# The order of work in the first layer's pipeline: recurrence, gate, ReLUs and norms rearranged

## The chip, the cores and the metric

One core of a Trainium2 chip runs the whole program. It has five engines with a queue of their own each: TensorE (PE in the rows, its weight loads PEld), VectorE (DVE), ScalarE (ACT), GpSimd (POOL) and SyncE (SP, which starts transfers). An engine works off its queue in order and waits for others by semaphores. The metric is the time of one execution in microseconds.

## The reference, cut to what matters

The program is two layers of a transformer-like network on 2 sequences of 2048 tokens with 256 channels. The change touches only the mixing block of the first layer:

```
h   = layernorm(x) * (1 + ca) + sa           # first norm, with the modulation rows
x   = ln(h, ln0);  h = ln(x, ln1)            # second and third norm
k, v, sr = Wk(mix(h)), Wv(mix(h)), sigmoid(Wr(mix(h)))
att = wkv(w, time_first, k, v)               # a recurrence over the tokens
x   = x + Wo(sr * att);  h2 = ln(x, ln2)     # residual and residual norm
kf  = square(relu(Wfk(mix(h2))))             # hidden layer, 1024 wide
out = x + sigmoid(Wfr(mix(h2))) * Wfv(kf)    # gate and back projection
x   = x_in + ga * out
```

`mix` blends each token with the one before it.

## The kernel before

The function `phase_mix` cuts the 4096 tokens into 8 chunks of 512 (`NK` = 8, four tiles of 128 tokens, `CT` = 4). A chunk passes five stages, and a loop of 12 turns (t = 0 to 11) is written out on every engine; in turn t chunk t is in the first stage, t-1 in the second and so on, so that turns 4 to 7 have all five stages and turns 8 to 11 run empty from the front. Nothing schedules: the order on each engine is the order in which the turn's calls are written, and semaphores carry the results over.

On VectorE a turn has these steps:

- `wkv_open(t-2, h)` (L682 to L690): for one half h of the channels, the maxima and the four exponents of the recurrence, written to `ex`. It sets `ex_ready`.
- `norm_first(t)` and `norm_second(t)` (L333 to L356): three norms of a new chunk. Each takes the statistics, hands the variance to GpSimd, which raises it to the power -1/2 (`root`, L326 and L328), and applies the result. The last apply, L356, sets `n3_ready`.
- `squares(t-4, half)` (L736): the square of half of the hidden layer `kf`, after its ReLUs.
- `wkv_sums` (L695 to L704) and `wkv_close` (L709 to L711): the sums of the recurrence with the exponentials that ScalarE made, and the division. Between them ScalarE inverts the denominators that L701 leaves (`inverse`).
- `residual(t-3)` (L718, L333, L338, L356): adds the output projection, takes the statistics and applies the norm; L356 waits for GpSimd's root.
- `mix_in(t-3)` (L729): the blend for the hidden layer.
- `gated(t-4)` (L742 to L747): multiplies by the back projection in PSUM, tile by tile, then adds and stores to `x0`.

On TensorE a turn has `hidden` (L497, eight outputs in two halves of four), `out_project` (L487), `project` (L476, for keys, values and receptance), `receptance` (L507), the transposes `turn_c` and `turn_n` (L204), and at the end `back` (L517), the back projection. The rows count two matmuls for each that the code writes. `back` has two PSUM slots (`j % 2` of `pO`), so that its tiles 2 and 3 wait until VectorE has read tiles 0 and 1 (`o_read`). The slots of `hidden`'s output `pF` are also two; an output waits until ScalarE's ReLU of the one two before has been done (`fk_free`).

On ScalarE a turn starts with `weights(t-2, 0)` (L551 loads the activation table, L552 makes the exponentials), which waits for `ex_ready`; then come the ReLUs of the first half (`relus`, L563), the copies of the projected keys (`projected`, L578), `inverse` (L556, L558), the ReLUs of the second half, the sigmoid of the gate (L570), the transposed chunks (`turned_2`, `turned_h`) and the second half's `weights`.

In turn 0 VectorE also blends the three projection weights (L768), between the first and the second norm; TensorE waits for that (`mixed`) before anything else.

## Time and profile before

| | |
|---|---|
| time, median of 3 runs | 3187.8 us (3186.88 to 3189.84) |
| time of the profiled execution | 3183.83 us |
| its span, first to last instruction | 3182.0 us |
| TensorE matmul busy over the span | 2514.7 us (79%) |
| VectorE busy | 1937.8 us (61%) |
| ScalarE busy | 1338.8 us (42%) |
| GpSimd busy | 105.9 us (3%) |
| mean granted TensorE clock | 0.895 of full speed |
| the changed block | from 38.64 us, its first transfer, to 718.8 us |

The profile is of one execution; times in it are counted from the first instruction. Busy shares are means over very different stages: only 680 of the 3182 us belong to the block that is changed, and the rest of the program is the same instructions before and after. So the shares of the whole say little here, and the views below are cut to the block.

### The profile page before, as it was taken

How to read it: one execution, taken by the hardware profiler on the slowest of the kernel's cores; microseconds unless marked ns; L12 is line 12 of the kernel's file. 1: busy time of each engine (PE TensorE's matmuls, PEld its weight loads, DVE VectorE, ACT ScalarE, POOL GpSimd, SP SyncE). 2: the span in 40 equal slices, each digit the busy share in tenths (PEclk: the TensorE clock that was granted, in tenths of full speed). 3: DMA queues.
4: the chain of work that ended last, by engine and by line, in shares of the span. 5: the costliest groups of instructions: out<-in, count | busy, mean ns of one | idle time of the engine just before them, and what ended most of it. 6: DMA issues, size and time to landing. Idle time of an engine off the chain costs nothing. (4 is left out here: it accounts for less than half of the span.)

```text
span 3182.0 us, 49679 instructions
## 1 busy us (share of the span) xinstructions
PE 2514.7 (79%) x14847; PEld 1397.9 (44%) x14847; DVE 1937.8 (61%) x4213; ACT 1338.8 (42%) x2966; POOL 105.9 (3%) x263
## 2 busy tenths in 40 slices
PE   5678787694988748999999999984478887668786
PEld 2234444462656422434433344433345555445554
DVE  4787776633122538888788887827644569962323
ACT  2343433323231432666566666661245554412222
POOL 1100000000000000000000000001000000000000
PEclk7889998896999966999999999997689989878998
DMA  3000000001000132011111100000000000000000
GB/s 107 20 7 14 14 7 7 7 14 40 1 0 0 63 122 58 25 30 32 33 25 31 39 24 22 2 22 14 0 1 1 1 1 1 1 30 1 27 0 26
DMA packets 76474, 69.20 MB, mean 22 GB/s; under 512 B 18454, under 2 KB 74006, under 8 KB 76230
## 3 DMA queue, kind: packets, MB, share of 16 engines
q1 hardware_dynamic: 72966, 64.47, 6.8%
q8 instruction: 117, 1.92, 0.2%
q10 hardware_dynamic: 3264, 1.77, 0.2%
q14 instruction: 127, 1.04, 0.1%
HBM read 48.72 MB, written 16.78 MB: 21 GB/s over the span
## 5 line engine op out<-in xcount | busy, mean ns | idle before, releaser
L1387 DVE TENSOR_REDUCE att_mx<-att_MX 128x1 f32<-128x512 f32 (+3 forms) x1280 | 704.8, 604 | 142.1 <-DVEq L1385 113.6
L1374 ACT ACTIVATE att_Pr<-att_ST 128x512 f32<-128x512 f32 (+3 forms) x1280 | 581.3, 541 | 296.4 <-ACTq L1373 279.8
L1256 PE MATMUL att_MX<-att_K,att_Q 48*128 48x512 bf16 (+3 forms) x1280 | 345.2, 361 | 77.2 <-PEq L1255 67.4
L1280 PE MATMUL att_ST<-att_Q,att_K 51*128 51x512 bf16 (+7 forms) x2560 | 337.8, 347 | 9.6 <-PEq L1278 8.0
L1300 PE MATMUL att_OV<-att_Pr,att_Vg 128*32 128x512 f32 (+3 forms) x2560 | 302.6, 545 | 0.1
L1256 PEld LDWEIGHTS att_MX<-att_K,att_Q 48*128 48x128 bf16 x1280 | 99.4, 94 | 389.2 <-issue 369.5
L497 PE MATMUL mix_pF<-mix_xm,cmw_Wfk 128*128 128x512 f32 x256 | 133.2, 676 | 66.9 <-ACT mix_kf L563 59.7
L1280 PEld LDWEIGHTS att_ST<-att_Q,att_K 51*128 51x128 bf16 (+1 forms) x2560 | 140.2, 94 | 93.1 <-issue 45.6
L517 PE MATMUL mix_pO<-cmw_Wfv,mix_kf 128*128 128x256 f32 x512 | 125.7, 408 | 30.3 <-DVE mix_sg L742 23.4
L925 PE MATMUL ffn_pF<-ffn_fT,ffn_w1T 128*128 128x512 f32 x256 | 117.0, 613 | 17.4 <-PEq L923 17.4
L517 PEld LDWEIGHTS mix_pO<-cmw_Wfv,mix_kf 128*128 128x128 f32 x512 | 104.3, 206 | 50.4 <-DVE mix_sg L742 26.2
L497 PEld LDWEIGHTS mix_pF<-mix_xm,cmw_Wfk 128*128 128x128 f32 x256 | 55.1, 219 | 138.1 <-ACT mix_kf L563 65.5
L964 DVE TENSOR_TENSOR ffn_o<-ffn_pO,ffn_b 128x256 f32<-128x256 f32 x32 | 13.6, 424 | 163.3 <-DVEq L963 163.3
L941 PE MATMUL ffn_pO<-ffn_w2T,ffn_g 128*128 128x256 f32 x512 | 111.7, 379 | 0.0
L1956 ACT ACTIVATE lgt_Pr<-lgt_pS,lgt_mx 128x128 f32<-128x128 f32 x256 | 90.1, 379 | 45.0 <-ACTq L1954 45.0
L941 PEld LDWEIGHTS ffn_pO<-ffn_w2T,ffn_g 128*128 128x128 f32 x512 | 96.8, 190 | 13.3 <-issue 0.5
L476 PE MATMUL mix_pK<-mix_hT,mix_Wb 128*128 128x512 f32 x192 | 100.3, 604 | 0.0
L1644 PE MATMUL rts_pA<-rts_Wo,rts_aT 128*128 128x256 f32 x128 | 47.4, 550 | 62.4 <-PEq L1640 62.4
L1264 PE MATMUL att_MX<-att_above,att_pick 64*128 64x128 bf16 x1024 | 95.5, 223 | 0.0
L1916 PE MATMUL lgt_pu<-lgt_xT,lgw_Wq 128*128 128x512 f32 x128 | 73.1, 725 | 25.9 <-PEq L1908 25.9
L2512 DVE TENSOR_REDUCE hvy_mx<-hvy_pu 128x1 f32<-128x512 f32 x32 | 22.0, 688 | 116.0 <-DVEq L2511 116.0
L2316 PE MATMUL hvy_pu<-xn,hvy_G 128*128 x384 | 87.9, 393 | 0.0
(328 smaller groups left out, 4080.4 us busy)
## 6 DMA issues: line engine op xcount, KB each, us to landing
qk_pieces<-qkv_piece SPq DMA_DIRECT2D x48, 256.0 KB, 2.6
att_Q<-qk_pieces SPq DMA_DIRECT2D x384, 32.0 KB, 1.8
att_K<-qk_pieces SPq DMA_DIRECT2D x336, 32.0 KB, 1.8
mix_xin<-in_x SPq DMA_DIRECT2D x8, 512.0 KB
mix_xres<-in_x SPq DMA_DIRECT2D x8, 512.0 KB, 3.7
out<-x SPq DMA_DIRECT2D x8, 512.0 KB, 2.9
mod_wmod<-in_L_wmod SPq DMA_DIRECT2D x2, 1536.0 KB, 8.2
ffw_w<-in_w SPq DMA_DIRECT2D x2, 1024.0 KB, 6.6
```

What stands on the lines that cost most here:

```text
L476: mm = pe.matmul(pK[:, o], W[shift][n][:, q, o * P:(o + 1) * P], hT[:, s, q, 1 - shift:CH + 1 - shift], start=(q == shift == 0), stop=(q = ...
L497: mm = pe.matmul(pF[:, o % 2], Wfk[:, q, o * P:(o + 1) * P], xm[:, 0, q], start=(q == 0), stop=(q == KD - 1))
L517: mm = pe.matmul(pO[:, j % 2, 0:D], kf[:, q, j * P:(j + 1) * P], Wfv[:, q], start=(q == 0), stop=(q == KH - 1))
L925: mm = pe.matmul(pF[:, m % 4], w1T[:, k, m * P:(m + 1) * P], fT[:, s, k], start=(k == 0), stop=(k == KD - 1))
L941: mm = pe.matmul(pO[:, j % 2, 0:D], g[:, s, k, j * P:(j + 1) * P], w2T[:, k], start=(k == 0), stop=(k == KH - 1))
L1256: mm = pe.matmul(MX[:, (u[0] + half) % 3, 0:cols], Q[k, 0, mxg[1], c, p, rr * P:(rr + 1) * P], K[k, 0, mxg[1], w, p, 0:cols], start=True, ...
L1264: mm = pe.matmul(MX[:, (u[0] + half) % 3, rr * P:(rr + 1) * P], pick[k, part], above2[k, part], start=False, stop=(part == 1))
L1280: mm = pe.matmul(ST[:, 2 * p + half, r0:], K[k, part, eg[1], n // CT, p, n % CT * P:(n % CT + 1) * P], Q[k, part, eg[1], c, p, r0:], start ...
L1300: mm = pe.matmul(OV[32 * h:32 * h + 32, r0:], Vg[:, eg[1], n, h], Pr[:, e % 2, h, r0:], start=(e == HEADS_AT[c]), stop=(e == ENDS[c]), til ...
L1374: act.activation(Pr[:, e % 2, 2 * half + p, r0:], ST[:, 2 * p + half, r0:], ACT.Exp).then_inc(p_ready, 1)
L1387: return dve.tensor_reduce(mx[:, c % 2, half, p, rr, w:w + 1], MX[:, (u[0] - 1) % 3, 0:cols], AX.X, ALU.max)
L1956: last = act.activation(Pr[:, w % 2, h], pS[:, w % 2, h], ACT.Exp, bias=mx[:, w % 2, h:h + 1], accum_out=den[:, w % 2, h:h + 1])
```

## The change

Five things are rearranged; the instructions stay the same but for the gate's multiplication.

- `wkv_open` of the first half is called one turn earlier, at the end of the turn behind `wkv_close(t-2, 1)` and ahead of `gated`, instead of at the start of the next turn.
- ScalarE does the first half's ReLUs ahead of `weights` at the start of the turn.
- `back` writes all four tiles into the four slots of `pA` in one piece, and `gated` multiplies them in one instruction of 1024 columns; `o_read` and `back_done` now count chunks.
- Statistics and apply are split: the third norm's apply (`norm_third`) stands behind `squares(t-4, 1)`, and the residual's apply (`residual_norm`) behind `wkv_close(t-2, 0)`.
- In turn 0 the blend of the weights moves behind the third norm, and TensorE waits for it only at the first projection.

```diff
                 def project(k, n):
                     if n == 0:
                         pe.wait_ge(hT_ready, k + 1)
+                        if k == 0:
+                            pe.wait_ge(mixed, 1)
...
-                def back(k, j):
-                    if j == 0:
-                        pe.wait_ge(sg_ready, k + 1)
-                        pe.wait_ge(kf_ready, 2 * k + 2)
-                    if j >= 2:
-                        pe.wait_ge(o_read, CT * k + j - 1)
-                    for q in range(KH):
-                        mm = pe.matmul(pO[:, j % 2, 0:D], kf[:, q, j * P:(j + 1) * P], Wfv[:, q], start=(q == 0), stop=(q == KH - 1))
+                def back(k):
+                    pe.wait_ge(sg_ready, k + 1)
+                    pe.wait_ge(kf_ready, 2 * k + 2)
+                    for j in range(CT):
+                        for q in range(KH):
+                            mm = pe.matmul(pA[:, j], kf[:, q, j * P:(j + 1) * P], Wfv[:, q], start=(q == 0), stop=(q == KH - 1))
                     mm.then_inc(back_done, 1)
...
                 for t in range(NK + STAGES - 1):
+                    if live(t - 4):
+                        relus(t - 4, 0)
                     if live(t - 2):
                         weights(t - 2, 0)
-                    if live(t - 4):
-                        relus(t - 4, 0)
...
                 def gated(k):
-                    for j in range(CT):
-                        dve.wait_ge(back_done, CT * k + j + 1)
-                        dve.tensor_tensor(sg[:, j], sg[:, j], pO[:, j % 2, 0:D], ALU.mult).then_inc(o_read, 1)
+                    dve.wait_ge(back_done, k + 1)
+                    dve.tensor_tensor(sg[:], sg[:], pA, ALU.mult).then_inc(o_read, 1)
...
                     if live(t - 2):
                         wkv_close(t - 2, 0)
+                    if live(t - 3):
+                        residual_norm(t - 3)
+                    if live(t - 2):
                         wkv_open(t - 2, 1)
+                    if live(t):
+                        norm_second(t)
                     if live(t - 4):
                         squares(t - 4, 1)
                     if live(t):
-                        norm_second(t)
+                        norm_third(t)
...
                     if live(t - 2):
                         wkv_close(t - 2, 1)
+                    if live(t - 1):
+                        wkv_open(t - 1, 0)
                     if live(t - 4):
                         gated(t - 4)
```

How the queues then stand, from the two built programs. First VectorE at the end of the first full turn, before: the end of the recurrence (L709 to L711), the gate (L742 to L747), and then the next turn with the opening (L682 to L690) and the first norm.

```order
L711 SCALAR_TENSOR_TENSOR mix_yc<-mix_ex 128x512
L742 TENSOR_TENSOR mix_sg<-mix_sg,mix_pO 128x256 x4
L745 TENSOR_TENSOR mix_sg<-mix_sg,mix_x 128x1024
L746 TENSOR_TENSOR mix_sg<-mix_sg,rows 128x1024
L747 TENSOR_TENSOR x<-mix_sg,mix_xres 128x1024
L682 COPY mix_st<-mix_carry 128x3
L683 SCALAR_TENSOR_TENSOR mix_st<-kvw_uw,mix_st,mix_kv 128x512
L685 SCALAR_TENSOR_TENSOR mix_ex<-mix_st,kvw_uw 128x512
```

The same place of the changed program, where the lines have shifted by a few.

```order
L712 SCALAR_TENSOR_TENSOR mix_yc<-mix_ex 128x512
L683 COPY mix_st<-mix_carry 128x3
L684 SCALAR_TENSOR_TENSOR mix_st<-kvw_uw,mix_st,mix_kv 128x512
L686 SCALAR_TENSOR_TENSOR mix_ex<-mix_st,kvw_uw 128x512
L688 SCALAR_TENSOR_TENSOR mix_pm<-mix_kv,kvw_uw,mix_st 128x512
L689 TENSOR_TENSOR mix_ex<-mix_kv,mix_st 128x512
L690 TENSOR_TENSOR mix_ex<-mix_st,mix_pm 128x512
L691 SCALAR_TENSOR_TENSOR mix_ex<-mix_kv,kvw_uw,mix_pm 128x512
L744 TENSOR_TENSOR mix_sg<-mix_sg,mix_pO 128x1024
```

The seven instructions of the opening have moved ahead of the gate, and four multiplications have become one.

VectorE in the middle of the same kind of turn, before: the opening's last instruction, the second square, then the second and third norm.

```order
L690 SCALAR_TENSOR_TENSOR mix_ex<-mix_kv,kvw_uw,mix_pm 128x512
L736 TENSOR_TENSOR mix_kf<-mix_kf 128x2048
L346 SCALAR_TENSOR_TENSOR x<-mix_w,mix_nmv,mix_ln 128x256 x4
L350 SCALAR_TENSOR_TENSOR x<-x,mix_nrs,mix_ln 128x256 x4
L333 BN_STATS mix_nst<-x 128x6 x4
L338 BN_AGGR mix_nmv<-mix_nst 128x2 x4
L356 TENSOR_SCALAR mix_w<-x,mix_nmv,mix_nrs 128x256 x4
L695 TENSOR_TENSOR mix_kv<-mix_ex,mix_kv 128x512
```

And now:

```order
L691 SCALAR_TENSOR_TENSOR mix_ex<-mix_kv,kvw_uw,mix_pm 128x512
L346 SCALAR_TENSOR_TENSOR x<-mix_w,mix_nmv,mix_ln 128x256 x4
L350 SCALAR_TENSOR_TENSOR x<-x,mix_nrs,mix_ln 128x256 x4
L333 BN_STATS mix_nst<-x 128x6 x4
L338 BN_AGGR mix_nmv<-mix_nst 128x2 x4
L739 TENSOR_TENSOR mix_kf<-mix_kf 128x2048
L356 TENSOR_SCALAR mix_w<-x,mix_nmv,mix_nrs 128x256 x4
L696 TENSOR_TENSOR mix_kv<-mix_ex,mix_kv 128x512
```

The square (L739) now stands between the third norm's statistics and its apply.

Third, ScalarE at the start of a full turn, before: table load and exponentials, four ReLUs, two copies.

```order
L551 ACT_TABLE_LOAD
L552 ACTIVATE mix_ex<-mix_ex 128x2048
L563 ACTIVATE mix_kf<-mix_pF 128x512 x4
L578 ACTIVATE mix_kv<-mix_pK 128x512 x2
L556 ACTIVATE mix_ex<-mix_ex 128x512
```

And now:

```order
L561 ACTIVATE mix_kf<-mix_pF 128x512 x4
L549 ACT_TABLE_LOAD
L550 ACTIVATE mix_ex<-mix_ex 128x2048
L576 ACTIVATE mix_kv<-mix_pK 128x512 x2
L554 ACTIVATE mix_ex<-mix_ex 128x512
```

The four ReLUs no longer stand behind the exponentials.

## Rows read from the trace of the kernel before

**Rows 1.** Windows: turns 4-7, 8-9, 10-11; busy us (instructions), then clock.
```profile
core 0: us, PE busy (x) PEld busy (x) DVE busy (x) ACT busy (x) POOL busy (x), PEclk, DMA share, GB/s
197.70:505.80 308.10, 249.08 (x774) 148.23 (x772) 230.84 (x440) 114.09 (x147) 20.27 (x32) 0.91 0.04 11
505.80:649.90 144.10, 107.36 (x323) 66.20 (x324) 89.23 (x133) 47.76 (x61) 2.54 (x4) 0.85 0.03 8
649.90:718.80 68.90, 62.63 (x238) 44.01 (x236) 26.85 (x36) 15.79 (x24) 1.27 (x2) 1.00 0.05 16
```
**Rows 2.** Timeline, VectorE, turn 6: start, length, line, operands, [idle before <-releaser].
```profile
351.72 0.16 DVE L682 COPY mix_st<-mix_carry 128x3 f32<-128x3 f32 x1
...
366.62 2.29 DVE L736 TENSOR_TENSOR mix_kf<-mix_kf 128x2048 f32<-128x2048 f32 x1 [2.13 <-ACTq L564]
...
374.31 0.69 DVE L701 TENSOR_TENSOR mix_ex<-mix_ex 128x512 f32<-128x512 f32 x1
...
381.57 1.38 DVE L356 TENSOR_SCALAR mix_n<-mix_x,mix_cmv,mix_crs 128x256 f32<-128x256 f32 x4 [1.61 <-POOL mix_crs L328]
382.87 0.69 DVE L709 TENSOR_TENSOR mix_ex<-mix_ex 128x512 f32<-128x512 f32 x1
...
385.40 0.17 DVE L682 COPY mix_st<-mix_carry 128x3 f32<-128x3 f32 x1
...
399.89 1.38 DVE L356 TENSOR_SCALAR mix_w<-x,mix_nmv,mix_nrs 128x256 f32<-128x256 f32 x4 [1.54 <-POOL mix_nrs L328]
...
420.20 0.42 DVE L742 TENSOR_TENSOR mix_sg<-mix_sg,mix_pO 128x256 f32<-128x256 f32 x1 [5.17 <-PE mix_pO L517]
423.66 0.42 DVE L742 TENSOR_TENSOR mix_sg<-mix_sg,mix_pO 128x256 f32<-128x256 f32 x1 [3.03 <-PE mix_pO L517]
...
428.06 0.16 DVE L682 COPY mix_st<-mix_carry 128x3 f32<-128x3 f32 x1
```
**Rows 3.** Timeline, TensorE, turn 6.
```profile
360.75 5.17 PE L497 MATMUL mix_pF<-mix_xm,cmw_Wfk 128*128 128x512 f32 x8 [10.03 <-ACT mix_kf L563]
...
376.08 7.03 PE L497 MATMUL mix_pF<-mix_xm,cmw_Wfk 128*128 128x512 f32 x16
382.94 3.62 PE L507 MATMUL mix_pO<-cmw_Wfr,mix_xm 128*128 128x256 f32 x16
...
414.76 8.86 PE L517 MATMUL mix_pO<-cmw_Wfv,mix_kf 128*128 128x256 f32 x32 [4.04 <-DVE mix_sg L742]
```
**Rows 4.** Timeline, ScalarE, start of turn 6.
```profile
357.01 1.28 ACT L551 ACT_TABLE_LOAD   x1 [23.38 <-DVE mix_ex L690]
358.30 1.91 ACT L552 ACTIVATE mix_ex<-mix_ex 128x2048 f32<-128x2048 f32 x1
```
**Rows 5.** Timeline, GpSimd and VectorE, where a root starts in turns 2 and 6.
```profile
103.00 0.78 POOL L326 TENSOR_SCALAR mix_nrs<-mix_nmv 128x4 f32<-128x4 f32 x1 [4.58 <-DVE mix_nmv L338]
103.00 0.69 DVE L695 TENSOR_TENSOR mix_kv<-mix_ex,mix_kv 128x512 f32<-128x512 f32 x1
...
358.92 0.23 POOL L326 TENSOR_SCALAR mix_nrs<-mix_nmv 128x4 f32<-128x4 f32 x1 [35.40 <-DVE mix_nmv L338]
358.92 1.67 DVE L346 SCALAR_TENSOR_TENSOR mix_w<-mix_xin,mix_nmv,rows 128x256 f32<-128x256 f32 x4
```
**Rows 6.** Timeline, VectorE and TensorE, turns 0 to 2.
```profile
50.63 0.61 DVE L768 TENSOR_SCALAR mix_Wb<-kvw_Wk,mix_omt 128x256 f32<-128x256 f32 x2 [0.53 <-issue]
...
62.78 1.94 PE L204 MATMUL mix_pT<-ident,mix_w 128*128 128x128 f32 x8 [28.16 <-DVE mix_w L356]
...
89.81 0.17 DVE L682 COPY mix_st<-mix_carry 128x3 f32<-128x3 f32 x1 [9.34 <-ACTq L580]
```
**Rows 7.** Waits of VectorE, turns 8 and 9: us in total, times, longest.
```profile
DVE mix_kf L736 <- ACTq L564: 22.0, 2, 11.1
DVE mix_sg L742 <- PE mix_pO L517: 14.9, 4, 5.4
DVE mix_kv L695 <- ACT mix_ex L552: 4.9, 2, 2.5
```

More of the change, by code:

```diff
@@ L483, in out_project @@
                     if k >= 2:
-                        pe.wait_ge(o_read, CT * (k - 1))
+                        pe.wait_ge(o_read, k - 1)
                     for j in range(CT):
@@ L503, in receptance @@
                     else:
-                        pe.wait_ge(o_read, CT * k)
+                        pe.wait_ge(o_read, k)
                     for j in range(CT):
@@ L521, in _ @@
                 cmw.wait(pe)
-                pe.wait_ge(mixed, 1)
                 for t in range(NK + STAGES - 1):
@@ L542, in _ @@
                     if live(t - 4):
-                        for j in range(CT):
-                            back(t - 4, j)
+                        back(t - 4)
             @block.scalar
@@ L675, in norm_second, with norm_third @@
                     nn.stats(dve, c, lambda j: x0[:, at + j])
+                def norm_third(k):
+                    at = tile0(k)
                     nn.apply(dve, lambda j: w[:, j], lambda j: x0[:, at + j]).then_inc(n3_ready, 1)
@@ L719, in residual, with residual_norm @@
                     cn.stats(dve, c, lambda j: x1[:, k % 2, j], a_read)
+                def residual_norm(k):
                     if k:
@@ L739, in gated @@
                     s, at = chunk(k)[1], tile0(k)
-                    for j in range(CT):
-                        dve.wait_ge(back_done, CT * k + j + 1)
-                        dve.tensor_tensor(sg[:, j], sg[:, j], pO[:, j % 2, 0:D], ALU.mult).then_inc(o_read, 1)
+                    dve.wait_ge(back_done, k + 1)
+                    dve.tensor_tensor(sg[:], sg[:], pA, ALU.mult).then_inc(o_read, 1)
                     dve.drain()
@@ L759, in _ @@
                 for t in range(NK + STAGES - 1):
-                    if live(t - 2):
-                        wkv_open(t - 2, 0)
                     if live(t):
                         norm_first(t)
-                    if t == 0:
-                        for b, share in ((1, omt), (0, tm)):
-                            for n in range(3):
-                                for q in range(KD):
-                                    dve.tensor_scalar(W[b][n][:, q], raw[n][:, q], share[:, n, q:q + 1], None, ALU.mult)
-                            dve.drain()
-                        dve.sem_inc(mixed, 1)
                     if live(t - 4):
@@ L782, in _ @@
                     if live(t):
-                        norm_second(t)
+                        norm_third(t)
+                    if t == 0:
+                        for b, share in ((1, omt), (0, tm)):
+                            for n in range(3):
+                                for q in range(KD):
+                                    dve.tensor_scalar(W[b][n][:, q], raw[n][:, q], share[:, n, q:q + 1], None, ALU.mult)
+                            dve.drain()
+                        dve.sem_inc(mixed, 1)
                     if live(t - 2):
```

## The prediction

> **What bounds the kernel now.** I read the block's windows first. Turns 4 to 7, in which all five stages run, take 308.1 us; VectorE is busy for 230.8 of them, TensorE for 249.1 at a granted clock of 0.91 [rows 1]. Neither is full, so something passes to and fro. VectorE's timeline says what: turn 6 lasts from 351.72 to 428.06, 76.3 us, and in it VectorE waits 2.13 for the first ReLUs, 1.61 and 1.54 for GpSimd's roots, 5.17 and 3.03 for the back projection, 13.5 in all [rows 2]. Everything between is back to back, so VectorE's queue is the path, and each of these waits is paid. TensorE has longer ones, 10.03 for a ReLU and 4.04 for VectorE to read a slot [rows 3], but both come from VectorE: the ReLU stands behind exponentials for which ScalarE idles 23.38 us, until the opening is done [rows 4], and the slot is read when VectorE gets to its gate. In turns 8 and 9 the norms are gone and the wait for ReLUs alone is 22.0, that for the back projection 14.9 [rows 7].
>
> **The change, part by part.** Turns 4 to 7 first, VectorE's own sum, with zero at the gate's multiplication.
>
> *Early opening and back in one piece.* The opening takes 5.3 (351.72 to 357.01 [rows 2, 4]). It now fills the time in which the back projection runs. TensorE's back projection takes 13.7: 64 matmuls of 256 columns, where sixteen of 512 take 6.9 from their start to the next step's (376.08 to 382.94 [rows 3]). The two waits of 8.2 go if it is done when VectorE arrives; I test that below. The wider multiplication moves the same columns; I set its saving to zero.
>
> *ReLUs first.* The first ReLUs then follow their matmuls, 7.7 after the back projection (6.9 and one ReLU, which I estimate at 0.6, a third of the exponential four times as wide, 1.91 [rows 4]). VectorE wants them after the gate, 5.2 (423.66 to 428.06 and 0.8 for the wider multiplication), and the first norm, 7.5 (357.0 to the start of the wait at 364.5 [rows 2]): at 12.7. The wait of 2.13 goes. What is late next is the exponentials, now behind the ReLUs: 7.7 + 1.28 + 1.91 = 10.9, wanted at 12.7 + 2.2 = 14.9. Covered by 4 us here; not in turns 8 and 9, below.
>
> *Norms split.* The residual's root now runs beside the close, which takes 2.5 (382.87 to 385.40 [rows 2]); the wait of 1.61 goes. The third norm's root runs beside the square, and here the trace warns: a root started together with a tensor_tensor (L695) had its first instruction last 0.78, just past that one's 0.69, instead of 0.23 as beside the scalar_tensor_tensor of the first norm [rows 5]. The square is a tensor_tensor of 2.29 us, so GpSimd would start only behind it and the apply would still wait. Bounds: wait gone (0) or kept (1.54). I take 1.4, by L695, the nearest row. The close begins with one 0.69 tensor_tensor alone; its root is then about 0.55 late and still covered.
>
> The Trainium skill, "SBUF — State Buffer", section "Who interferes with whom", says that a VectorE instruction with two SBUF inputs and a GpSimd instruction that reads SBUF shut each other out for the whole instruction. L695 and L326 agree. L346 also has two SBUF inputs, and L326 beside it stayed at 0.23, so here the rule goes further than the row. By the rule the close's three instructions would all hold GpSimd up and the residual's wait would stay: a rival below.
>
> VectorE's turn is then 76.3 - 13.5 + 1.4 = 64.2.
>
> *Does TensorE keep up?* A turn holds five steps of sixteen 512-wide matmuls (two hidden halves, three projections), 34.3; output projection and receptance, 3.4 each; back, 13.7; two transposes, 0.9 each at full clock (half of 1.94 [rows 6], which was at the lower one): 56.6. Its one forced stop is in the hidden layer's second half: ScalarE does those ReLUs behind the inverse, which waits for the denominators. VectorE has them at 5.2 + (375.00 - 351.72 - 5.3 - 2.13) = 21.1 [rows 2]; inverse and one ReLU make it 23.0. Then 3.4 hidden, 3.4 receptance, 0.9 and 0.9 transposes, two projections 13.8, back 13.7, and some 2 for ScalarE's copies: 61.1. If the clock falls in the stop it costs about 2 more (32 matmuls in 8.86 after 4.04 idle, where 6.9 is full pace; eight in 5.17 after 10.03, where 3.4 is [rows 3]): 63.1. Both are under 64.2, so the back projection is read without a wait, with 1 to 3 us to spare. Transposing the new chunk needs the third norm, which ends 18.3 before VectorE's turn does (sums, blend and close, from 401.3 to the gate at some 414.3, 5.17 and two multiplications ahead of 420.20 [rows 2], and the opening), at 45.9; TensorE comes to it at 46 to 48. So a turn is 64.3, and four save 308.2 - 257.2 = 51.0.
>
> *Start.* The blend is six overlapping pairs, the first of 0.61 [rows 6], and two drains: some 3.5. It no longer stands ahead of the second norm, nor does its 0.53 of idle; the transposition at 62.78 comes 3.9 earlier. The blend now runs beside that transposition and ScalarE's copy, some 3.6, so TensorE's new wait holds nothing up. The keys are ready 3.9 earlier; VectorE waits 9.34 for them [rows 6], so the 3.5 it now does there are covered. Turn 3 saves one residual root, 1.6. Together 5.5.
>
> *Turns 8 and 9* took 144.1 [rows 1]; 5.3 of opening have moved into turn 7, so 138.8 are to be compared. From one back projection's end to the next: turn 8 is TensorE's own, 56.6 less one transpose and 1.8 of stops, 57.5. In turn 9 the projections are gone, 35.1 of matmuls remain, and TensorE meets VectorE twice. It comes to the ReLU stop at 13.7 (6.9 + 3.4 + 3.4); the denominators are at 10.9 (exponentials, late by about 1) + 6.2 = 17.1, the ReLU at 19.0: 5.3 idle. The second square is ready at 17.1 + 8.8 + 5.3 + 2.2 = 33.4, where 8.8 is 375.00 to 385.40 less 1.61 [rows 2]; TensorE wants it some 4 earlier. With 2 of low clock each, 35.1 + 5.3 + 4 + 4 = 48.4, say 49. Saving: 138.8 - 106.5 = 32.3.
>
> *Turns 10 and 11* ran at full clock, TensorE 62.63 busy of 68.9 [rows 1]: nothing to take. The last gate loses 0.8, since its first three quarters no longer run under the back projection.
>
> *At zero:* no transfer moves; the input loads hang on the first norm's and the gate's end as before. `out_project` now waits for one reading of the gate, over 5 us before it comes. Behind VectorE's wait for the back projection stands the next first norm, which was there before too.
>
> **Sum.** 5.5 + 51.0 + 32.3 - 0.8 = 88.0. From the profiled 3183.8 (span 3182.0) that is 3095.8; the median of the runs shown lies 4.0 above it: **3099.8**.
>
> **Rivals.**
> - *TensorE sets the turn.* If its stops let the clock fall more often than once a turn, by 2 us each, or ScalarE's copies come later, it passes 64.3. At 68 a turn: 36.2 in turns 4 to 7 and about 30 in 8 and 9, 71 in all, 3117. For it: only 1 to 3 us to spare, and the clock was 0.85 in turns 8 and 9. Against: 1.00 in turns 10 and 11, where TensorE has short stops only [rows 1].
> - *The close hides no root either*, if its two scalar_tensor_tensors hold GpSimd up as L695 does: some 1.4 stay in the turns 3 to 7 where VectorE leads, about 7: 3107. Against: L346 [rows 5]. This is how the Trainium skill's rule above would have it.
> - *Both roots hidden and the clock full:* 62.9 a turn, turn 9 at 45: 98 saved, 3090.
> - *The change does not do what it says at the gate:* if the back projection only starts when VectorE has closed, one piece of 13.7 against 5.3 of cover leaves 8.4, what was there before. Then turns 4 to 7 save four times 3.7, 8 and 9 the ReLU wait less the new ones, about 17: 37 in all, 3151. Against: what back needs (the sigmoid and the second square, at about 43) is there long before.
> - *Slower.* TensorE held at 1.2 GHz through the dense turns, with fewer rests than now. A turn would be twice 56.6, 113 against 76.3; four cost 147, turn 8 about 40 more: 3370. It decides below a mean clock of 56.6/76.3 = 0.74. Against: 0.91, 0.85 and 1.00 [rows 1]; it fell after idle, not after work.
>
> **How the numbers follow.** A difference under 0.2%, 6.4 us, is about what a measurement can't tell from no change. Chances: the forecast 0.58 (3090 to 3110), TensorE sets the turn 0.18, the close's root 0.10, both hidden 0.08, gate as before 0.04, slower 0.02. The likeliest gives 3100. The range must take in the third, fourth and most of the second: 3086 to 3124, leaving out some 0.15. Every case but the last is faster: 0.97; within 0.2% 0.01, slower 0.02.
>
> **What would show it.** Turns 4 to 7 of about 64 us, VectorE's wait for the back projection and for first ReLUs near zero, its wait behind the residual's root gone and behind the third norm's at about 1.4; TensorE without the 10.03 and 4.04, with a stop of 2 to 6 ahead of the second half's ReLUs; the clock above 0.95 there; the keys of chunk 0 some 4 us earlier. I am wrong if a wait for the back projection of more than 2 us is left in each turn, if turns 8 and 9 together take over 115, or if the rest of the program does not simply shift.

## The result, and the profile after

| | before | after | ratio (95% interval) |
|---|---|---|---|
| median beside each other | 3188.8 us, 3186.9 to 3193.0 | 3107.9 us, 3103.7 to 3111.1 (4 runs) | 0.9744 (0.9727 to 0.9761) |
| median, a second measurement | 3186.3 us, 3183.3 to 3193.6 (9 runs) | 3101.3 us, 3098.3 to 3108.4 (5 runs) | 0.9734 (0.9718 to 0.9749) |
| profiled execution | 3183.8 us, span 3182.0 | 3111.1 us, span 3109.3 | |
| the block, first transfer to last gate | 38.64 to 718.75: 680.1 us | 37.99 to 631.43: 593.4 us | |

The changed kernel is 2.6% faster; 3099.8 was forecast. In the block 86.7 us are gone, where the forecast said 88.0.

These are the windows of the profile after. The first row runs from turn 4's first norm (197.0) to turn 7's last gate, the next are turns 8 and 9, turns 10 and 11, and the program behind the block.

```profile
core 0: us, PE busy (x) PEld busy (x) DVE busy (x) ACT busy (x) POOL busy (x), PEclk, DMA share, GB/s
197.00:454.80 257.80, 237.83 (x771) 142.59 (x770) 230.00 (x429) 114.85 (x148) 40.52 (x32) 0.97 0.04 13
454.80:563.20 108.40, 96.99 (x321) 62.09 (x320) 83.99 (x120) 47.03 (x60) 4.58 (x4) 0.94 0.03 10
563.20:631.40 68.20, 61.55 (x236) 43.71 (x234) 26.07 (x30) 15.68 (x24) 1.27 (x2) 0.98 0.06 16
631.40:3109.00 2477.60, 2006.47 (x13231) 1095.10 (x13231) 1464.72 (x3302) 1101.08 (x2639) 61.45 (x191) 0.89 0.07 22
```

Against [rows 1], VectorE is busy for as long as before (230.0 of 230.8 us) in a stretch that is 50 us shorter, so what has gone is waiting. TensorE's busy time fell as its clock rose, from 249.1 at 0.91 to 237.8 at 0.97. The last row ends the span; its 2477.6 stand against 2463.3 before (3182.0 less 718.7), for the same number of matmuls. That was not forecast and is taken up below.

VectorE's timeline of turn 6 (326.4 to 391.0; columns start, duration, line, operation, tile, count, and in brackets the idle time with what ended it) answers to [rows 2]:

```profile
334.00 2.29 DVE L739 TENSOR_TENSOR mix_kf<-mix_kf 128x2048 f32<-128x2048 f32 x1
...
350.03 1.38 DVE L356 TENSOR_SCALAR mix_n<-mix_x,mix_cmv,mix_crs 128x256 f32<-128x256 f32 x4 [0.23 <-DVEq L107]
...
365.77 1.38 DVE L356 TENSOR_SCALAR mix_w<-x,mix_nmv,mix_nrs 128x256 f32<-128x256 f32 x4 [1.31 <-POOL mix_nrs L328]
...
385.72 1.21 DVE L744 TENSOR_TENSOR mix_sg<-mix_sg,mix_pO 128x1024 f32<-128x1024 f32 x1
```

No bracket stands at the square (it waited 2.13 for the ReLUs) nor at the gate (5.17 and 3.03 for the back projection). The residual's apply (mix_n) waits only for VectorE's own drain. One wait is left, the 1.31 behind the third norm's root.

TensorE in the same turn, which answers to [rows 3]:

```profile
344.25 5.40 PE L499 MATMUL mix_pF<-mix_xm,cmw_Wfk 128*128 128x512 f32 x8 [3.79 <-ACT mix_kf L561]
...
370.17 13.98 PE L517 MATMUL mix_pO<-cmw_Wfv,mix_kf 128*128 128x256 f32 x64
383.99 7.03 PE L499 MATMUL mix_pF<-mix_xm,cmw_Wfk 128*128 128x512 f32 x16
```

The back projection is one piece of 14.0 and ends at about 384.0, 1.7 before VectorE's gate asks for it; that is the whole margin. The stop of 10.03, in the hidden layer's first half, is gone. One of 3.79 has come in the second half, where there was none; after it eight matmuls take 5.40, where the eight ahead of it take 3.59.

GpSimd's roots in that turn, beside the square, beside the close, and beside the second square:

```profile
334.00 2.38 POOL L326 TENSOR_SCALAR mix_nrs<-mix_nmv 128x4 f32<-128x4 f32 x1 [4.25 <-DVE mix_nmv L338]
...
347.43 0.78 POOL L326 TENSOR_SCALAR mix_crs<-mix_cmv 128x4 f32<-128x4 f32 x1 [9.63 <-DVE mix_cmv L338]
348.36 1.51 POOL L328 TENSOR_TENSOR mix_crs<-mix_crs,mix_cpower 128x4 f32<-128x4 f32 x1
...
362.17 2.38 POOL L326 TENSOR_SCALAR mix_nrs<-mix_nmv 128x4 f32<-128x4 f32 x1 [12.31 <-DVE mix_nmv L338]
364.70 1.04 POOL L328 TENSOR_TENSOR mix_nrs<-mix_nrs,mix_npower 128x4 f32<-128x4 f32 x1
```

An instruction of 0.23 lasts 2.38 beside the square of 2.29, and GpSimd's second instruction starts only then. Beside the close (0.69 each) the first lasts 0.78 and the second 1.51 instead of 1.04: late, but done at 349.87, just before the apply.

The waits of turns 8 and 9, VectorE's first and TensorE's second (us in total, times, longest), answer to [rows 7]:

```profile
DVE mix_kv L696 <- ACT mix_ex L550: 7.9, 4, 3.2
DVE mix_kf L739 <- ACTq L562: 4.5, 2, 2.3
DVE mix_sg L744 <- PE mix_pO L517: 2.2, 2, 1.2
```

```profile
PE mix_pF L499 <- ACT mix_kf L561: 5.1, 1, 5.1
PE mix_pO L517 <- DVE mix_kf L739: 4.8, 1, 4.8
```

22.0 and 14.9 have become 4.5 and 2.2, while the exponentials (L550), now behind the ReLUs, cost 7.9 instead of 4.9.

At the start the first copy of the opening (to be held against [rows 6]):

```profile
85.50 0.17 DVE L683 COPY mix_st<-mix_carry 128x3 f32<-128x3 f32 x1 [7.37 <-ACTq L578]
```

It comes 4.3 us earlier, 3.7 if counted from the first transfer, and still waits for the keys.

### The profile page after: what moved, and what is told of

Read it like the earlier page. It is cut to its first block and busy times, and to the rows that moved or that the text cites. A ratio compares the mean times of both kernels' runs of the same rounds, so it can differ in the third digit from the quotient of the medians.

```text
span 3109.3 us, 49655 instructions
## 1 busy us (share of the span) xinstructions
PE 2516.3 (81%) x14847; PEld 1399.0 (45%) x14847; DVE 1937.6 (62%) x4189; ACT 1341.3 (43%) x2966; POOL 129.0 (4%) x263
## 3 DMA queue, kind: packets, MB, share of 16 engines
q14 instruction: 128, 1.04, 0.1%
## 5 line engine op out<-in xcount | busy, mean ns | idle before, releaser
L499 PE MATMUL mix_pF<-mix_xm,cmw_Wfk 128*128 128x512 f32 x256 | 126.2, 648 | 25.3 <-ACT mix_kf L561 19.2
L517 PE MATMUL mix_pO<-cmw_Wfv,mix_kf 128*128 128x256 f32 x512 | 115.1, 387 | 6.2 <-DVE mix_kf L739 4.8
L561 ACT ACTIVATE mix_kf<-mix_pF 128x512 f32<-128x512 f32 x64 | 37.6, 595 | 141.1 <-PE mix_pF L499 141.1
```

Of the source, the lines that this page charges most:

```text
L499: mm = pe.matmul(pF[:, o % 2], Wfk[:, q, o * P:(o + 1) * P], xm[:, 0, q], start=(q == 0), stop=(q == KD - 1))
L517: mm = pe.matmul(pA[:, j], kf[:, q, j * P:(j + 1) * P], Wfv[:, q], start=(q == 0), stop=(q == KH - 1))
```

## The experiments

"Block" is from the first transfer to the end of the last gate, and a turn from one gate's end to the next; both are read from the profile of each kernel. The program behind the block is the same in all kernels here.

| kernel | block us | turns 5, 6, 7 | turns 8, 9, 10 | behind the block | time us |
|---|---|---|---|---|---|
| before | 680.1 | 77.5, 76.3, 77.8 | 72.0, 72.0, 36.4 | 2463.3 | 3183.8 |
| before again | 681.3 | 76.0, 77.2, 78.9 | 71.9, 71.9, 36.5 | 2463.3 | 3186.1 |
| after | 593.4 | 64.8, 64.6, 63.8 | 57.7, 50.7, 35.8 | 2477.9 | 3111.1 |
| after again | 591.6 | 64.4, 64.3, 64.2 | 57.7, 49.9, 35.1 | 2469.4 | 3101.3 |
| opening late | 606.1 | 69.2, 68.3, 68.3 | 59.8, 53.2, 34.9 | 2465.4 | 3112.8 |
| exponentials first | 592.3 | 64.8, 64.6, 63.3 | 58.4, 49.2, 34.9 | 2472.2 | 3105.8 |
| norms in one piece | 599.0 | 66.3, 66.1, 65.7 | 54.8, 50.9, 35.7 | 2475.5 | 3115.7 |
| back in two slots | 646.6 | 74.3, 72.7, 73.9 | 65.8, 58.5, 36.4 | 2473.0 | 3160.1 |
| square with a column | 589.9 | 64.2, 64.2, 64.2 | 56.4, 50.9, 33.7 | 2471.9 | 3102.6 |
| blend beside the root | 591.7 | 64.4, 64.4, 64.0 | 56.6, 50.2, 35.8 | 2467.0 | 3100.0 |
| second ReLUs first | 594.2 | 64.5, 64.6, 63.2 | 58.9, 50.4, 35.8 | 2463.8 | 3098.4 |
| square in four | 586.2 | 63.6, 63.3, 63.2 | 56.3, 50.9, 33.7 | 2468.4 | 3095.1 |
| square in four, second ReLUs first | 591.1 | 63.6, 63.3, 63.3 | 59.1, 50.4, 35.8 | 2469.2 | 3100.6 |
| blend beside the root, second ReLUs first | 592.5 | 64.4, 63.8, 64.0 | 59.0, 49.3, 35.8 | 2475.2 | 3108.8 |

The time is that of the profiled execution. What lies behind the block differs by up to 15 us from one execution to the next, so edits worth a few us are judged by the block.

### Undoing one part each

**The opening at the start of the next turn.**

```diff
                 for t in range(NK + STAGES - 1):
+                    if live(t - 2):
+                        wkv_open(t - 2, 0)
                     if live(t):
...
-                    if live(t - 1):
-                        wkv_open(t - 1, 0)
```

> The changed kernel with one part undone: the recurrence of the first half is opened at the start of the next turn again, behind the gate. The block (first transfer to last store) took 593.4 us in the changed kernel's profile, 680.1 before. Theory: the opening's 5.3 us are cover for the back projection, and the denominators, on which the hidden layer's second half hangs, come 5.3 later behind each gate; a turn 4 to 7 then takes about 67.5 instead of 64.5, with 2 to 4 of wait for the back projection, turns 8 and 9 together about 5 more: block +18, total near 3126. Rival: VectorE paces the turn whatever the place of the opening, because TensorE has room: block +0 to +3, no wait for the back projection.

Measured: median 3116.6 us, ratio to before 0.9784 (0.9767 to 0.9801); block 12.7 longer. VectorE's waits from 200 to 480:

```profile
DVE mix_sg L744 <- PE mix_pO L517: 16.5, 4, 5.0
```

The wait for the back projection is back, 4.1 a turn, so the early opening does hide it. Before, it was 8.2 a turn, so with the four slots half of it is gone even without the early opening. The 12.7 is less than expected: turns 5 to 9 cost 17.2 more, but turn 4's gate comes 3.6 earlier, as no opening lies ahead of it. The waits of turns 8 and 9 here show something else:

```profile
DVE mix_kv L696 <- ACT mix_ex L550: 7.4, 4, 3.7
DVE mix_sg L744 <- PE mix_pO L517: 6.8, 1, 6.8
DVE mix_ex L710 <- ACT mix_ex L556: 1.7, 1, 1.7
```

No wait for ReLUs is among them, nor is one in turns 5 to 7, where before had 8.4 in all, besides the 22.0 of [rows 7]. With the opening late, the new order of the ReLUs removes their wait by itself.

**Exponentials ahead of the first ReLUs again.**

```diff
+                    if live(t - 2):
+                        weights(t - 2, 0)
                     if live(t - 4):
                         relus(t - 4, 0)
-                    if live(t - 2):
-                        weights(t - 2, 0)
```

> The changed kernel with one part undone: ScalarE makes the exponentials ahead of the first half's ReLUs again. Theory: once the opening stands a turn earlier, the exponentials' input is ready before the back projection ends, so the ReLUs are held up by about 1 to 3 us only, inside TensorE's slack: block within 2 us of 593.4 (a little less is possible in turns 8 and 9, where VectorE waits for the exponentials), total within noise of the changed kernel. Rival: the order of the ReLUs is what removed the 10 us wait of TensorE in each turn and the 11 us of VectorE in turns 8 and 9: block +20 or more.

Measured: median 3106.2 us, ratio 0.9747 (0.9731 to 0.9763); block 1.1 shorter, which is within what two profiles of one kernel differ by (593.4 and 591.6). VectorE's wait for ReLUs is nought in turns 5 to 7 and 5.2 in turns 8 and 9. Once the opening is early, the exponentials' input is there when the ReLUs' is, and their order is worth nothing. Turns 8 and 9 take 107.6 with the old order, 108.4 and 107.6 with the new.

**Statistics and apply in one piece.**

```diff
                     if live(t - 3):
                         residual(t - 3)
+                        residual_norm(t - 3)
                     if live(t - 2):
                         wkv_close(t - 2, 0)
-                    if live(t - 3):
-                        residual_norm(t - 3)
...
-                    if live(t):
-                        norm_second(t)
                     if live(t - 4):
                         squares(t - 4, 1)
                     if live(t):
+                        norm_second(t)
                         norm_third(t)
```

> The changed kernel with one part undone: both norms applied right behind their statistics again, and the second square ahead of the second norm. Theory: VectorE paces turns 3 to 7 and pays 1.4 to 1.6 more for the residual's root and 0.2 more for the third norm's, whose wait the split did not remove (1.31 measured beside the square): about 1.8 in each of five turns, block +8 to +9. Rival: TensorE has become the bound, and VectorE's waits of 1.5 vanish in its slack: block +0 to +3.

Measured: median 3110.6 us, ratio 0.9747 (0.9723 to 0.9770); block 5.6 longer, less than the 8 to 9 expected. VectorE's waits from 200 to 465:

```profile
DVE mix_n L356 <- POOL mix_crs L328: 6.5, 4, 1.6
DVE mix_w L356 <- POOL mix_nrs L328: 6.2, 4, 1.5
```

Turns 5 to 7 lengthen by 1.5 to 1.9, which is the residual's root: that half of the split works. The third norm's wait is 1.5 with the root unsplit and 1.3 with it split: that half hides next to nothing. Turn 8 is 2.9 shorter unsplit, and that is why the block lost less. TensorE needs 57.69 in both kernels, from the start of its next hidden layer to the same place a turn later (449.35 to 507.04, and 456.24 to 513.93 unsplit). But unsplit it is that much further ahead: VectorE's turn 7 ends 8.4 after that start instead of 5.5.

**The back projection tile by tile in two slots.**

```diff
                     for j in range(CT):
+                        if j >= 2:
+                            pe.wait_ge(o_read, CT * k + j - 1)
                         for q in range(KH):
-                            mm = pe.matmul(pA[:, j], kf[:, q, j * P:(j + 1) * P], Wfv[:, q], start=(q == 0), stop=(q == KH - 1))
-                    mm.then_inc(back_done, 1)
+                            mm = pe.matmul(pO[:, j % 2, 0:D], kf[:, q, j * P:(j + 1) * P], Wfv[:, q], start=(q == 0), stop=(q == KH - 1))
+                        mm.then_inc(back_done, 1)
...
-                    dve.wait_ge(back_done, k + 1)
-                    dve.tensor_tensor(sg[:], sg[:], pA, ALU.mult).then_inc(o_read, 1)
+                    for j in range(CT):
+                        dve.wait_ge(back_done, CT * k + j + 1)
+                        dve.tensor_tensor(sg[:, j], sg[:, j], pO[:, j % 2, 0:D], ALU.mult).then_inc(o_read, 1)
```

Two other waits for `o_read` count tiles again to match.

> The changed kernel with one part undone: back projection in two slots again, the gate tile by tile. Theory: with two slots the second half of the back projection can't start before VectorE reaches the gate, so its 6.9 us and a low clock behind the stop lie bare in every turn, as the 5.2 and 3.0 did before: about 8 in each of turns 4 to 9, less 0.8 at the end, block +40 to +48, total near 3152. Rival: the early opening alone covers the back projection, and the four slots are worth little: block +10 or less.

Measured: median 3155.9 us, ratio 0.9896 (0.9880 to 0.9913); block 53.1 longer, more than expected. TensorE's and VectorE's waits from 200 to 500:

```profile
PE mix_pO L519 <- DVE mix_sg L747: 39.1, 4, 10.1
```

```profile
DVE mix_sg L747 <- PE mix_pO L519: 34.6, 8, 6.2
```

With two slots the back projection stops half-way until VectorE reads, and VectorE is then in the opening: the stop of 4.04 in [rows 3] grows to 10.1, and the second half is late for VectorE by 6.0 and 3.0, where it was 5.2 and 3.0 before. At the gate the early opening pays only together with the four slots.

### The wait that is left

Two things were open: what holds GpSimd up beside the square, and whether VectorE's 1.3 is worth anything.

**The square as a scalar_tensor_tensor with a column of ones**, the kind of L346, beside which the root ran freely in [rows 5].

```diff
-                    dve.tensor_tensor(part, part, part, ALU.mult).then_inc(kf_ready, 1)
+                    dve.scalar_tensor_tensor(part, part, one[:, 0:1], part, ALU.mult, ALU.mult).then_inc(kf_ready, 1)
```

`one` is a column of ones that VectorE writes ahead of the turns.

> The changed kernel with the square of the hidden layer made by a scalar_tensor_tensor whose scalar is a column of ones, in place of a tensor_tensor; the result is the same. Theory, from the rows of the first norm: this form with a column as its scalar does not hold GpSimd off, so the root's first instruction beside the second square takes 0.23 instead of 2.38, VectorE's wait of 1.31 for it goes, and turns 4 to 7 are 1 to 1.3 shorter unless TensorE binds: block -3 to -5. Rival: every VectorE instruction with two inputs in SBUF holds GpSimd off: 2.4 and the wait of 1.3 stay, block within 0.5.

Measured: one execution, 3102.6 us; block 589.9. All instructions of VectorE and GpSimd from 363.0 to 366.4:

```profile
363.08 0.23 POOL L326 TENSOR_SCALAR mix_nrs<-mix_nmv 128x4 f32<-128x4 f32 x1 [12.30 <-DVE mix_nmv L338]
363.08 2.35 DVE L740 SCALAR_TENSOR_TENSOR mix_kf<-mix_kf,mix_one 128x2048 f32<-128x2048 f32 x1
363.45 2.88 POOL L328 TENSOR_TENSOR mix_nrs<-mix_nrs,mix_npower 128x4 f32<-128x4 f32 x1
366.37 1.38 DVE L356 TENSOR_SCALAR mix_w<-x,mix_nmv,mix_nrs 128x256 f32<-128x256 f32 x4 [0.93 <-POOL mix_nrs L328]
```

The first instruction gets in, the second is held until the square has ended (365.43) and finishes 0.9 after it; VectorE waits 0.93 instead of 1.31. So a scalar_tensor_tensor with a column holds GpSimd up as well. The theory that the kind of instruction decides falls, and with it that reading of L346. The block is 1.7 and 3.5 shorter than in the two profiles of after, which looks like the 3 to 5 of the theory; but turns 5 to 7 stay at 64.2, and the difference lies in turns 8 to 10 (141.0 against 144.2 and 142.7).

**The square in four pieces.**

```diff
-                    part = kf[:, HALF * half:HALF * half + HALF]
-                    dve.tensor_tensor(part, part, part, ALU.mult).then_inc(kf_ready, 1)
+                    for o in range(HALF * half, HALF * half + HALF):
+                        last = dve.tensor_tensor(kf[:, o], kf[:, o], kf[:, o], ALU.mult)
+                    last.then_inc(kf_ready, 1)
```

> The square of a half is written as four tensor_tensors of 512 columns each in place of one of 2048. Theory: what shuts GpSimd out is one running VectorE instruction with two inputs in SBUF, of whatever kind, until its end; the first norm's root got through beside L346 because that is four instructions of 0.42, not because it is a scalar_tensor_tensor. Then the third norm's root runs between the pieces (first instruction at most 0.8, second at most 1.7 instead of 2.38 and 1.04 to 1.26) and VectorE's wait of 1.3 at L356 is under 0.4. Yet the turn hardly shortens, 64.0 to 64.5, since TensorE's way from the second half's ReLUs to the end of the back projection is then the longer one: VectorE is to wait about 1 for the back projection or for the inverse instead; block from first transfer to last store 590 to 593. Rival A (the kind of instruction decides): the wait stays at 1.3, block 592 to 594. Rival B (VectorE alone sets the turn): turn 63.1, block 586 to 588.

Measured: one execution, 3095.1 us, the lowest of any profiled one; block 586.2. VectorE and GpSimd around the second square:

```profile
361.24 0.78 POOL L326 TENSOR_SCALAR mix_nrs<-mix_nmv 128x4 f32<-128x4 f32 x1 [12.31 <-DVE mix_nmv L338]
361.24 2.50 DVE L739 TENSOR_TENSOR mix_kf<-mix_kf 128x512 f32<-128x512 f32 x4
...
362.17 1.26 POOL L328 TENSOR_TENSOR mix_nrs<-mix_nrs,mix_npower 128x4 f32<-128x4 f32 x1
...
363.65 1.37 DVE L356 TENSOR_SCALAR mix_w<-x,mix_nmv,mix_nrs 128x256 f32<-128x256 f32 x4
```

The same operation on the same data, cut in four, holds GpSimd for 0.78 instead of 2.38, and the apply waits for nothing. Where GpSimd is held up here, what holds it is the one running instruction, to its end. The other half of my expectation failed: I had thought that a loop through both engines was as long as VectorE's sum, and that the turn would stay at 64.0 or more. It fell to between 63.2 and 63.6, and the block by 5.4 to 7.2 against the two profiles of after; in turns 5 to 7 no wait of VectorE for another engine is left, and VectorE alone sets the turn (rival B). Some 2 to 3 us of the block's gain lie in turns 8 to 10, and most of that isn't shown to come from the cutting: in turn 9 the back projection runs in 14.05 instead of 17.10 and 15.57 in the profiles of after, and turn 10 is 33.7 long instead of 35.8 and 35.1; but both are so with the uncut square with a column, too (14.05 and 33.7).

**The blend beside the root** (the second square ahead of the second norm, and the blend between the third norm's statistics and its apply):

```diff
-                    if live(t):
-                        norm_second(t)
                     if live(t - 4):
                         squares(t - 4, 1)
                     if live(t):
+                        norm_second(t)
+                    if live(t - 3):
+                        mix_in(t - 3)
+                    if live(t):
                         norm_third(t)
...
-                    if live(t - 3):
-                        mix_in(t - 3)
```

> The changed kernel with the second square ahead of the second norm again and the blend for the hidden layer between the third norm's statistics and its apply. The blend is four scalar_tensor_tensors with a column as scalar, 2.7 us. Theory: they leave GpSimd free, the third norm's wait of 1.31 goes to under 0.3, and in turns 8 and 9 the blend fills VectorE's wait for the exponentials (2.8): block -3 to -7. Rival: GpSimd is held off by these as well, and the new chunk is ready 1.2 later, so that the back projection ends later: block +0 to +5.

Measured: one execution, 3100.0 us; block 591.7, no gain. GpSimd beside the blend, and VectorE's close:

```profile
365.76 0.23 POOL L326 TENSOR_SCALAR mix_nrs<-mix_nmv 128x4 f32<-128x4 f32 x1 [14.51 <-DVE mix_nmv L338]
365.76 2.74 DVE L732 SCALAR_TENSOR_TENSOR mix_xm<-mix_h2T,cmw_cm,mix_xm 128x512 f32<-128x512 f32 x4
366.14 1.27 POOL L328 TENSOR_TENSOR mix_nrs<-mix_nrs,mix_npower 128x4 f32<-128x4 f32 x1
```

```profile
378.76 0.69 DVE L710 TENSOR_TENSOR mix_ex<-mix_ex 128x512 f32<-128x512 f32 x1 [1.12 <-ACT mix_ex L556]
```

The root is hidden, and the time returns as 1.12 at the close. The blend puts the norm's apply off; its chunk is transposed later, ScalarE's copies of that (L586) come later, and the inverse (L556) stands behind them.

**The second half's ReLUs ahead of the inverse**, against TensorE's stop of 3.79:

```diff
                         projected(t - 1, 0)
+                    if live(t - 4):
+                        relus(t - 4, 1)
                     if live(t - 2):
                         inverse(t - 2, 0)
                     if live(t - 4):
-                        relus(t - 4, 1)
                         receptance(t - 4)
```

> The changed kernel with the second half's ReLUs ahead of the inverse of the denominators on ScalarE. TensorE's stop of about 4 us in the hidden layer's second half, and the lower clock behind it, should go in every turn. Theory: VectorE paces turns 4 to 7, so these stay within 0.7 each; TensorE paces turn 9, which gets 5 to 7 shorter, and turn 8 by up to 2: block -5 to -9. Rival: TensorE paces all of them, and each of turns 4 to 9 gets 3 us or more shorter: block -18 or more.

Measured: one execution, 3098.4 us; block 594.2, no gain. TensorE in turn 6:

```profile
337.66 7.03 PE L499 MATMUL mix_pF<-mix_xm,cmw_Wfk 128*128 128x512 f32 x16
346.91 3.72 PE L509 MATMUL mix_pO<-cmw_Wfr,mix_xm 128*128 128x256 f32 x16 [2.22 <-DVE mix_cst L333]
352.49 1.09 PE L204 MATMUL mix_pT<-ident,mix_n 128*128 128x128 f32 x8 [1.86 <-DVE mix_n L356]
```

The stop is gone; TensorE, with time to spare, waits 2.22 and 1.86 for VectorE a little later. It does not set the turn. In turn 9, from which I expected 5 to 7, the stop of 5.1 is gone too, but two of 3.3 and 1.9 have come, and the one for the second square is 6.4 instead of 4.8: 50.4 against 50.7.

**Both together**, timed five times each: the square in four with the ReLUs first, and the blend with the ReLUs first.

> As the one before, and the second half's ReLUs stand ahead of the inverse on ScalarE, which takes TensorE's stop ahead of the hidden layer's second half away. Theory: neither edit shortens a turn alone, because a loop through both engines (denominators on VectorE, inverse and ReLU on ScalarE, TensorE to the end of the back projection, the gate) is as long as VectorE's own sum; together they do: turns 4 to 7 at 63.0 to 63.4 each, block 586 to 589, about 5 us under the changed kernel. Rival: a stop elsewhere (receptance behind the residual, transposition behind the norm) makes up the loop again: 64.4 a turn, block 592 to 595, same time.

> The second-half ReLUs ahead of the inverse, and the blend between the third norm's statistics and its application, with the second square ahead of the second norm, so that the root runs beside the blend's four short instructions. Theory of the two-engine loop: 62.8 to 63.2 a turn in turns 4 to 7, block 585 to 589. Rival: the inverse stays late behind the copies of the transposed chunk, as in the version without the ReLUs moved (1.12 a turn at L710): 64.0 to 64.4, block 590 to 593.

Measured: 3099.1 us (3097.1 to 3100.6), ratio 0.9722 (0.9709 to 0.9735), and 3101.0 us (3093.8 to 3108.8), ratio 0.9724 (0.9711 to 0.9738). VectorE's waits from 200 to 455, of the first and of the second:

```profile
DVE mix_ex L711 <- ACT mix_ex L556: 0.3, 1, 0.3
```

```profile
DVE mix_ex L711 <- ACT mix_ex L556: 3.5, 4, 0.9
```

With the square in four the turns are 63.3 with the ReLUs moved or not: the ReLUs add nothing, as they added nothing alone, and cost 2.8 in turn 8 (59.1 against 56.3). With the blend the close still waits, 0.9 a turn: the rival was right. The intervals of both ratios overlap with that of after (0.9718 to 0.9749), so neither is shown to be faster. My theory for the first, that the two edits work only together, is wrong: the square in four reaches 63.3 alone. It is better than after by its block and was timed once only.

### What lies behind the block

> The changed kernel once more, unchanged, for the spread of the part behind the block, which no edit touches. It took 2463.3 us from the block's last store to the end in the profile of before, 2477.9 in the first profile of the changed kernel, 2465.4, 2472.2, 2475.5 and 2473.0 in the profiles of four kernels in which one part is undone. Theory: the block's 593.4 us come out within 0.5, and the part behind it lies anywhere from 2463 to 2478, since it varies from execution to execution. Rival: the denser block ahead of it makes it longer by 10 us or more each time: 2474 or more again, and in all executions of this run.

> The kernel before once more, for a second profile. Theory: the part of the program behind the layer varies between executions of one kernel by some 15 us, with TensorE's busy time (1986 to 2006 in the profiles so far for the same matmuls), so the block is 680.1 within 1 and the whole difference to the first profile lies behind it, between 2460 and 2480. Rival: the change itself lengthens what follows it; then this profile's rest is within 2 of 2463.

The windows behind the block, of after again, of the second ReLUs first, and of before again (after itself is above: 2477.6 long, 2006.47 busy):

```profile
631.00:3099.00 2468.00, 1997.25 (x13231) 1090.96 (x13231) 1463.53 (x3301) 1100.39 (x2639) 61.97 (x191) 0.90 0.08 22
```

```profile
632.80:3096.00 2463.20, 1989.79 (x13231) 1086.42 (x13231) 1463.40 (x3302) 1100.15 (x2639) 61.98 (x191) 0.90 0.08 22
```

```profile
721.03:3184.09 2463.06, 1983.10 (x13231) 1084.39 (x13231) 1463.47 (x3301) 1099.14 (x2639) 61.27 (x191) 0.90 0.07 22
```

With 13231 matmuls in every case, TensorE is busy for 1983 to 2006 us, and the longer ones go with the longer stretch; VectorE's busy time stays at 1463 to 1465. TensorE's granted clock goes along: 0.89 in the longest stretch, 0.90 in the others. The 14.6 us that after's first profile lost there are not a fixed price of the change: a second execution of the same kernel lost 6.1, and another with the second ReLUs first 0.5. The two blocks came out at 591.6 and 681.3, 1.8 and 1.2 off the first profiles, a little more than I had expected. But both profiles of before have 2463.3, just below the 2463.8 to 2477.9 of the twelve others. By my expectation the second of before should have shown a difference, and it showed none: that was the sign that I had named for the rival, by which the change itself lengthens what follows. The medians lean the same way. After's is 80.9 and 85.0 below before's in the two measurements, while its last gate comes 87.3 to 90.9 earlier in the profiles, so that 2 to 10 us of the block's gain are lost outside it; for each of the six other kernels timed more than once a loss comes out too, between 0.3 and 7.1. Executions of before range over 10 us all the same (3183.3 to 3193.6), without a profile of the slow end. So the changed kernel seems to lose some us behind the block in the median, with a lower clock; why the clock is lower there stays open.

## Why the prediction was right

Point by point, forecast against measured:

| | forecast | measured |
|---|---|---|
| start, to turn 4's first norm | 5.5 | 5.3 |
| turns 4 to 7 | 257.2, saves 51.0 | 257.8, saves 50.4 |
| turns 8 and 9 | 57.5 + 49, saves 32.3 | 57.7 + 50.7, saves 30.4 |
| last two turns | -0.8 | 0.6 |
| sum in the block | 88.0 | 86.7 (the parts are rounded) |
| program behind it | shifts | 14.6 and 6.1 longer in two profiles |

(Start: 38.64 to 197.7 and the opening of 5.3 that followed, 164.4, against 37.99 to 197.04, 159.1.)

- **The mechanism at the gate was right.** The opening fills the back projection's time, the gate waits for nothing in turns 4 to 6 and for 0.23 in turn 7, and the two undoings show how the pair works: with the four slots and a late opening 4.1 of the wait of 8.2 a turn is left, and the early opening takes that away; without the slots it does nothing at the gate. The size of that dependence I had too small: without the slots 53.1 of the 86.7 are gone, without the opening 12.7.
- **The ReLUs' wait went**, and for more reasons than I gave. I credited it to their new order, and with the opening late the order does remove it, in turns 5 to 9. But the early opening alone removes it as well in turns 5 to 7, and all but 5.2 of the 22.0 in turns 8 and 9: what was late was the opening, on which the exponentials hung [rows 4]. Either part is enough, so undoing the order costs nothing, and none of the saving is the order's own once the opening is early.
- **Norms.** The residual's wait went, as forecast, and its undoing costs 1.5 to 1.9 a turn. The third norm's wait stayed at 1.31 in turns 4 to 6 of the first profile (0.93 twice in the second), where I had taken 1.4 between 0 and 1.54, and the change hides 0.2 of it. The row I chose (L695) was the right one and the reason beside it half wrong: not the tensor_tensor as a kind, but one long instruction. The rule of the Trainium skill, "SBUF — State Buffer", section "Who interferes with whom", that an instruction of VectorE with two SBUF inputs and one of GpSimd that reads SBUF exclude each other for the whole instruction, agrees with the square in either form (2.38; 2.88) and with the close (0.78; 1.51), but not with turn 7 of either profile of after, shown at the end. By it I made a rival of 3107 in which the close hides no root. The hold is there and the wait is not: the close's instructions last only 0.69 each, the two delays come to 0.55 and 0.47, and the root still ends with the close.
- **TensorE keeps up.** The stop is 2.0 in turn 4 and 3.8 to 4.2 in turns 5 to 7, inside the 2 to 6 I gave; the clock is 0.97, where I asked for more than 0.95; the turn stays VectorE's. Taking the stop away changes nothing, so the rival in which TensorE sets the turn is out.
- **Turns 8 and 9** came out 1.9 longer, all but 0.2 of it in turn 9. Its two stops are 5.1 and 4.8 (5.3 and 4 forecast); the back projection after the second takes 17.10 instead of 13.98, 3.1 at a low clock where I had put 2.
- **The small terms** hold to a few tenths. At the start I let the idle of 0.53 ahead of the second norm go with the blend; it is still there (0.52), and the first transposition comes 3.5 earlier, counted from the first transfer, where I had 3.9. The last two turns save 0.6 instead of losing 0.8: the wider gate does end 0.8 later behind the back projection, but it does so at the end of turn 9 already, where this count begins.
- **"The rest of the program simply shifts" was the step that failed**, and I had named it as one that would show me wrong. It accounts for most of the 8.1 by which the first median, 3107.9, lies above 3099.8, since the block came within 1.3. That the second, 3101.3, comes so near is in part luck: what lies behind the block differs by up to 15 us from one execution to the next.

## What to carry to other kernels

When an engine waits for a result that comes in pieces through few buffers, moving other work into the wait helps only if the producer can finish meanwhile: give it all its buffers first (here half of the wait went with them before any work was moved), then move the work. Two engines that wait for each other in every turn are better shortened by finding the one that is never idle in between; a stop of the other may be cut at no gain at all (3.8 us here). A short wait behind GpSimd may lie in the length of the VectorE instruction beside it: here cutting each of two squares of 2.29 us into four cost 0.2 apiece and took away a wait of up to 1.3, about 1 us a turn.

## What the runs showed of the hardware that was not expected

- GpSimd's 0.23 us instruction lasts 2.38 beside one tensor_tensor of 2.29 and 0.78 beside four of a quarter each. In other turns its first instruction takes 0.23 beside the same square and its second is held instead (2.85 in turn 6 of the second profile of after, where the first has 2.38 and 1.04); by the profile both engines start within 0.01 us of each other either way. Which of the two happens changes from execution to execution, and VectorE's wait with it, 0.93 or 1.31.
- Neither happens in turn 7 of after, nor in that of its second profile. The square starts 0.47 late, 0.01 behind GpSimd's second instruction, GpSimd's lasts 1.04 and the square 2.33 as if each were alone, and the third norm's apply waits for nothing; turn 7 is 63.8 long instead of 64.6:

```profile
426.77 0.23 POOL L326 TENSOR_SCALAR mix_nrs<-mix_nmv 128x4 f32<-128x4 f32 x1 [12.32 <-DVE mix_nmv L338]
427.15 1.04 POOL L328 TENSOR_TENSOR mix_nrs<-mix_nrs,mix_npower 128x4 f32<-128x4 f32 x1
427.16 2.33 DVE L739 TENSOR_TENSOR mix_kf<-mix_kf 128x2048 f32<-128x2048 f32 x1 [0.47 <-issue]
```

  So two such instructions can overlap; in turn 6 of the kernel with the late opening they start 0.01 apart in the same order, and GpSimd's lasts 3.19. Why it goes one way or the other these runs don't tell.
- Beside L346, four instructions of 0.48, GpSimd's pair takes 0.23 and 1.04, the same as with VectorE idle; beside the blend, also a scalar_tensor_tensor with a column and four of 0.74, 0.23 and 1.27. Why the former shows no delay at all these runs don't tell.
- The same 13231 matmuls kept TensorE busy for between 1983 and 2006 us, the most where the granted clock was lowest (0.89 against 0.90).
